# SiLU attention of 512 tokens beside the norm, turns and queries of the other 512

**Profile.** One profiled execution on the slowest core, in us unless ns is written; L12 is line 12 of the kernel. 1 busy time (PEld: TensorE's weight loads), 2 busy tenths in 40 slices (PEclk: granted clock), 3 DMA queues, 4 the chain that ended last, 5 costly groups with the idle time before them and its releaser, 6 DMA issues.

```text
span 415.4 us, 7386 instructions; the slowest of 8 cores (412.3 to 415.4 us)
## 1 busy us (share of the span) xinstructions
PE 366.6 (88%) x2882; PEld 265.8 (64%) x2892; DVE 290.0 (70%) x602; ACT 215.0 (52%) x453; POOL 114.0 (27%) x128
## 2 busy tenths in 40 slices
PE   1799999978898998997989899998989998778995
PEld 1378878745566665995435587886745555546995
DVE  5589997957777663697697869988402457874853
ACT  2377432246666560614691187624777860663630
POOL 3382010035967755320000200215513001412001
PEclk9999999999999999999999999999999999989999
DMA  7780008000000000000002000010291008400000
GB/s 198 224 260 3 0 0 254 1 2 2 2 2 2 8 2 2 3 0 30 2 2 76 2 1 2 0 25 2 55 244 54 2 4 234 146 0 0 2 2 26
DMA packets 17980, 19.44 MB, mean 47 GB/s; under 512 B 6418, under 2 KB 15293, under 8 KB 17946
## 3 DMA queue, kind: packets, MB, share of 16 engines
q1 hardware_dynamic: 16058, 16.34, 13.6%
q10 hardware_dynamic: 1888, 2.63, 2.1%
HBM read 18.71 MB, written 0.26 MB: 46 GB/s over the span
## 4 chain that ended last, share of the span: by engine, by line
PE 46%; DVE 28%; ACT 11%; POOL 6%; issue 6%; DMA 2%; SPq 0%; POOLq 0%; DVEq 0%; ACTq 0%
PE PS L433 28%; PE PS L953 4%; DVE R L1982 4%; ACT R L1626 3%; POOL R L1302 3%; PE PS L663 3%; DVE R L1996 3%; ACT R L1498 3%; DMA R<-in_xT_dram 2%; DVE nm L1884 2%; DVE st L1704 2%; PE PS L647 2%; PE PS L623 2%; POOL XT L1319 2%; DVE XT L1765 1%
## 5 line engine op out<-in xcount | busy, mean ns | idle before, releaser
L1498 ACT ACTIVATE R<-PS,nm 128x256 f32<-128x256 f32 x80 | 36.8, 474 | 27.1 <-DVE nm L1884 25.6
L1302 POOL TENSOR_TENSOR R<-R,rs 128x1024 f32<-128x1024 f32 x20 | 37.6, 1894 | 33.5 <-DVE rs L1891 33.5
L1884 DVE TENSOR_REDUCE nm<-PS 128x4 f32<-128x1024 f32 x20 | 24.4, 1225 | 16.5 <-PE PS L623 9.2
L1626 ACT ACTIVATE R<-PS 128x1024 f32<-128x1024 f32 x32 | 31.0, 1021 | 8.3 <-PE PS L953 8.3
L1901 DVE COPY R<-PS 128x512 f32<-128x512 f32 x40 | 27.3, 687 | 10.2 <-PE PS L647 10.1
L1249 POOL TENSOR_TENSOR rstd<-ve,nhalf 128x2 f32<-128x2 f32 x16 | 12.5, 784 | 75.0 <-DVE ve L1711 75.0
L663 PE MATMUL PS<-R 128*64 128x128 f32 x320 | 26.3, 285 | 3.2 <-DVE R L1901 3.1
L647 PE MATMUL PS<-ident,R 128*128 128x128 f32 x160 | 25.8, 285 | 3.7 <-POOL R L1302 3.6
L433 PE MATMUL PS<-R 128*128 128x256 f32 (+1 forms) x104 | 26.3, 400 | 1.4 <-ACT R L1513 0.7
L1257 POOL TENSOR_TENSOR rstd<-ve,nhalf 128x1 f32<-128x1 f32 (+1 forms) x8 | 5.1, 638 | 77.4 <-DVE ve L1728 77.4
L647 PEld LDWEIGHTS PS<-ident,R 128*128 128x128 f32 x160 | 16.9, 140 | 12.6 <-issue 11.3
(11 more groups left out here) (306 smaller groups left out, 918.8 us busy)
## 6 DMA issues: line engine op xcount, KB each, us to landing
R<-in_K_rwkv_dram SPq DMA_DIRECT2D x2, 1024.0 KB, 10.1
R<-in_V_rwkv_dram SPq DMA_DIRECT2D x2, 1024.0 KB, 10.9
R<-in_wqkv_l_dram SPq DMA_DIRECT2D x3, 512.0 KB, 11.2
R<-in_fside_dram SPq DMA_DIRECT2D x2, 616.0 KB, 8.0
X<-in_x_dram SPq DMA_DIRECT2D x4, 256.0 KB, 5.1
R<-in_xT_dram SPq DMA_DIRECT2D x1, 1024.0 KB, 9.8
R<-in_w_fcT_dram SPq DMA_DIRECT2D x1, 1024.0 KB, 10.2
R<-in_w_projT_dram SPq DMA_DIRECT2D x1, 1024.0 KB, 12.0
```

The source lines that it names most:

```text
L1302: pool.tensor_tensor(E[:, i % 2, h:h + 4], E[:, i % 2, h:h + 4], rs[:, i % 2, h:h + 4].unsqueeze(2).to_broadcast([P, 4, KEYS]), ALU.mult). ...
L1498: ins = act.activation(E[:, i % 2, x], s[:, e, j], ACT.Exp, bias=nm[:, i % 2, x:x + 1], accum_out=sm[:, i % 2, x:x + 1])
L1626: act.activation(Pb[:, k % PB_SLOTS].rearrange("p e k n -> p (e k n)"), s.rearrange("p b n -> p (b n)"), ACT.Exp).then_inc(S1.free, 1)
L1884: dve.tensor_reduce(nm[:, i % 2, h:h + 4].rearrange("p (j e) -> p j e", j=2), s, AXX, ALU.max, negate=True).then_inc(nm_ready, 1)
```

**Timings so far.**

- time, median of 3 runs: 416.51 us (415.47 to 417.07)
- time of the profiled execution: 417.1 us
- its span on the slowest core (core 0): 415.4 us
- spans of the 8 cores: 412.3 to 415.4 us
- mean granted TensorE clock of the cores: 0.995 to 1.000
- TensorE matmul busy: 366.6 us (88%)
- VectorE busy: 290.0 us (70%)
- ScalarE busy: 215.0 us (52%)
- GpSimd busy: 114.0 us (27%)

**Task.**

```python
def _L0_xattn_ref(query, key, value, mask, Wq, bq, Wk, bk, Wv, bv, Wo):
    # HIDDEN 256, HEADS 16, HEAD_DIM 16, SCALE = 16 ** -0.5
    q = _split_heads(query @ Wq.T + bq)
    k = _split_heads(key @ Wk.T + bk)          # key, value: 77 rows of context
    v = _split_heads(value @ Wv.T + bv)
    scores = jnp.einsum('bhqd,bhkd->bhqk', q, k) * SCALE
    scores = jnp.where(mask == 0, -1e9, scores)
    attn = jax.nn.silu(scores)
    out = jnp.einsum('bhqk,bhkd->bhqd', attn, v)
    return out.transpose(0, 2, 1, 3).reshape(B, Sq, HIDDEN) @ Wo.T

x = _layernorm(x + _L0_attn_ref(x, ...), axis=-1)
x = _layernorm(x + _L0_xattn_ref(x, ctx_1024, ctx_1024, mask, ...), axis=-1)
x = _layernorm(x + _L0_ffn_ref(x, ...), axis=-1)
```

**Change tried.** Queries of tokens 512 to 1023, and the turns of units 2 and 3, move into the loop of the SiLU attention on TensorE, ScalarE and VectorE. They use bank 7 as a ring of one bank. The head values of three of the four groups all use bank 6; the last uses bank 7. The turn of unit 1 is put between the two halves of the last output tile. The VectorE program before the loop is written out in a new order, with the low-rank preparation in two parts; the load of SiLU's table moves ahead of the first query copy; several products with zeros are dropped.

```diff
@@ -48,6 +48,8 @@
 WP = PAIRS * (T + 2)
 WD = WP // 2
 LEAD = 3
+QUERY_AT = (2, 4)
+QUERY_BY = (4, 6)
 SILU_PAIRS = ((0, 2), (4, 6), (1, 3), (5, 7))
 SILU_UNITS = NH * DC * 4
 AT_SLOTS = 6
@@ -287,7 +289,8 @@
         TR = ring("probT_bank", [bk[i] for i in (1, 2)])
         OR = ring("wout_bank", [bk[i] for i in (0, 3)])
         SS = ring("silu_bank", [PS[:, 2 * i:2 * i + 2, :] for i in range(3)])
-        SO = ring("values_bank", [bk[6], bk[7]])
+        SO = ring("values_bank", [bk[i] for i in (6, 6, 6, 7)])
+        MX = ring("mixed_bank", [bk[7]])
         S1 = ring("self_bank", [PS[:, 2 * i:2 * i + 2, :] for i in range(3)])
         O1 = ring("sout_bank", [bk[6]])
         R1 = ring("den_bank", [bk[7]])
@@ -416,6 +419,9 @@
             def total(self, q, k=None):
                 return self.job(q) if k is None else k
 
+        def turn_ring(k):
+            return MX if k in (2, 3) else V
+
         def heads(buf, i):
             return buf[:, D * i:D * i + D].rearrange("p (h d) -> p h d", h=H)
 
...
@@ -442,19 +448,25 @@
                 for _ in range(n):
                     mm(s, zeros[:, 0:P], zeros[:], start=True, stop=True)
 
-            def turn(u, src, q=V, spins=0):
-                xn[0] += 1
+            def claim_turn(q):
                 if g.claim(q):
                     pe.wait_ge(q.free, g.space(q))
-                s = g.bank(q)
-                spin(spins, s)
+                mark("turn", q)
+                return g.bank(q)
+
+            def turn_into(s, u, src, q):
+                xn[0] += 1
                 pe.wait_ge(xn_ready, xn[0])
                 for c in range(DC):
                     for j in range(2):
                         ins = pe.transpose(s[:, 256 * c + P * j:256 * c + P * j + P],
                                            src[:, 2 * u + j, P * c:P * c + P], ident[:])
                 ins.then_inc(q.full, 1)
-                mark("turn", q)
+
+            def turn(u, src, q=V, spins=0):
+                s = claim_turn(q)
+                spin(spins, s)
+                turn_into(s, u, src, q)
 
             def await_turned():
@@ -720,11 +732,14 @@
                 if u == U - 1:
                     low_rank_columns()
                     turn(0, X)
+                    turned = claim_turn(V)
                 if g.claim(V):
                     pe.wait_ge(V.free, g.space(V))
                 s = g.bank(V)
                 for j in range(2):
                     t = 2 * u + j
+                    if t == T - 1:
+                        turn_into(turned, 1, X, V)
                     accumulate(s[:, D * j:D * j + D],
                                [pair for p in range(PAIRS) for pair in split3(
                                    lambda i: (oTH, oTL)[i][:, p, P * t:P * t + P], lambda i: woP[:, i, p])], last=False)
@@ -734,26 +749,20 @@
                                      [(OHT[:, h, P * t:P * t + P], hoP[:, i, h]) for h in range(2) for i in range(2)], first=False)
                 ins.then_inc(V.full, 1)
             mark("l0", V)
-            turn(1, X)
 
             pe.wait_ge(xw0_split, 1)
 
-            for n in range(NH):
-                for m in range(DC):
-                    if n == 0 and m == DC - 1:
-                        turn(2, X)
-                        turn(3, X)
-                    if m == 0:
-                        turns = g.job(V)
-                    if g.claim(V):
-                        pe.wait_ge(V.free, g.space(V))
-                    s = g.bank(V)
-                    if n == 0 and m == 0:
-                        spin(7, s)
-                    if m == 0:
-                        pe.wait_ge(V.free, turns)
-                    accumulate(s, project(lambda i, c: xw0[:, i, c, P * m:P * m + P], lambda i, c: xh(i, c, n))).then_inc(V.full, 1)
-                    mark("q", V)
+            def query(n, m, q):
+                if g.claim(q):
+                    pe.wait_ge(q.free, g.space(q))
+                s = g.bank(q)
+                if m == 0:
+                    pe.wait_ge(q.free, g.total(q, marks["turn"][-1]))
+                accumulate(s, project(lambda i, c: xw0[:, i, c, P * m:P * m + P], lambda i, c: xh(i, c, n))).then_inc(q.full, 1)
+                mark("q", q)
+
+            for m in range(DC):
+                query(0, m, V)
             pe.wait_ge(us_ready, 1)
             for i in range(2):
                 if g.claim(A):
@@ -785,11 +794,12 @@
             def silu_out(i):
 
                 if i % 2 == 0:
-                    if g.claim(SO):
-                        pe.wait_ge(SO.free, g.space(SO))
+                    g.claim(SO)
                     slot[0] = g.bank(SO)
                     if i == SILU_UNITS // 2 - 2:
                         spin(6, slot[0])
+                    elif i:
+                        pe.wait_ge(SO.free, i // 2)
                 if i == SILU_UNITS // 2 - 1:
                     spin(3, SS.bank(2 * i - 1)[:, 0])
                 pe.wait_ge(masked, 2 * i + 2)
@@ -801,19 +811,23 @@
                 if i % 2 == 1:
                     ins.then_inc(SO.full, 1)
 
-            pe.wait_ge(V.free, g.total(V, marks["q"][DC - 1]))
-            spin(3, V.bank(g.job(V)))
+            pe.wait_ge(V.free, g.total(V, marks["q"][0]))
             pe.wait_ge(A.free, g.total(A))
             for i in range(SILU_UNITS // 2 + 2):
-                if i == 1:
-                    pe.wait_ge(V.free, g.total(V))
-                    spin(5, SO.banks[0])
-                if i == 2:
-                    spin(4, SO.banks[1])
+                if i in QUERY_BY:
+                    pe.wait_ge(MX.free, g.total(MX, marks["q"][DC + QUERY_BY.index(i)]))
+                if i == SILU_UNITS // 2 - 1:
+                    pe.wait_ge(MX.free, g.total(MX))
                 if i < SILU_UNITS // 2:
                     silu_scores(i)
+                if i == 0:
+                    pe.wait_ge(V.free, g.total(V))
+                if i < 2:
+                    turn(2 + i, X, MX)
                 if i >= 2:
                     silu_out(i - 2)
+                if i in QUERY_AT:
+                    query(1, QUERY_AT.index(i), MX)
             pe.wait_ge(SS.free, g.total(SS))
             spin(3, SS.banks[0][:, 0])
             pe.wait_ge(SO.free, g.total(SO))
...
@@ -1527,17 +1542,20 @@
             evac_T(0)
             evac_T(1)
             g.take(A)
-            for n in range(NH):
-                if n == 1:
-                    act.activation(warmed[:, 0:1], ones[:, 0:1], ACT.Silu)
-                for m in range(DC):
-                    if n == 0 and m == DC - 1:
-                        evac_T(2)
-                        evac_T(3)
-                    job = marks["q"][DC * n + m]
-                    act.wait_ge(V.full, job)
-                    act.activation(qH[:, m, NC * n:NC * n + NC], V.bank(job - 1), ACT.Identity,
-                                   bias=cols[:, 6 + m:7 + m]).then_inc(qh_ready, 1)
+            act.activation(warmed[:, 0:1], ones[:, 0:1], ACT.Silu)
+
+            def query_high(n, m, q):
+                job = marks["q"][DC * n + m]
+                act.wait_ge(q.full, job)
+                act.activation(qH[:, m, NC * n:NC * n + NC], q.bank(job - 1), ACT.Identity,
+                               bias=cols[:, 6 + m:7 + m]).then_inc(qh_ready, 1)
+
+            def heads_copy(i):
+                act.wait_ge(SO.full, g.take(SO))
+                act.activation(oTx[:, i % DC, NC * (i // DC):NC * (i // DC) + NC], g.bank(SO), ACT.Copy).then_inc(SO.free, 1)
+
+            for m in range(DC):
+                query_high(0, m, V)
             for i in range(2):
                 act.wait_ge(A.full, g.take(A))
                 act.activation(uS[0:LRK, 4 * P * i:4 * P * i + 4 * P], g.bank(A)[0:LRK], ACT.Copy).then_inc(A.free, 1)
@@ -1545,10 +1563,12 @@
             for k in range(SILU_UNITS):
                 act.wait_ge(SS.full, g.take(SS))
                 act.activation(at(k)[0:S2], g.bank(SS)[0:S2], ACT.Silu, scale=DK ** -0.5).then_inc(SS.free, 1)
-                if k in (8, 12):
-                    i = k // 4 - 2
-                    act.wait_ge(SO.full, g.take(SO))
-                    act.activation(oTx[:, i % DC, NC * (i // DC):NC * (i // DC) + NC], g.bank(SO), ACT.Copy).then_inc(SO.free, 1)
+                if k in (1, 3):
+                    evac_T(2 + k // 2)
+                if k in (5, 9):
+                    query_high(1, k // 9, MX)
+                if k in (7, 11):
+                    heads_copy(k // 4 - 1)
             evac_T(0)
             evac_T(1)
             def z_evac(n):
...
@@ -1929,23 +1950,26 @@
                 rows = slice(HT // 2 * h, HT // 2 * h + HT // 2)
                 ternary(W2P[:, rows], W2T[:, rows], sc2[:].unsqueeze(1).to_broadcast([P, HT // 2, D]), above2)
 
-            def low_rank():
+            high = uW[:, :, 0:64].rearrange("p m (b k) -> p m b k", b=2)[:, :, :, 0:RANK]
```

(62 more changed lines are left out.)

**Estimate beforehand.** The prediction took VectorE to bound the SiLU attention loop. An earlier loop start, VectorE's added work and new stalls summed as -7.5 + 2.8 + 1.3 = -3.4 us, giving 413.1 us, range 411.2 to 415.6.

**Outcome.** Faster: a run takes 0.56% less time than it did.

The changed kernel takes 413.95 us (median of 6 runs) against 416.07 us for the kernel before (6 runs beside it). The ratio of the times is 0.9944, with a 95% interval of 0.9924 to 0.9963, which is 2.3 us; between the two medians it is 2.1 us. Forecast were 3.4. In the profiled execution the spans of the eight cores are 409.9 to 411.8 us.

The account below looks back on a forecast made before the run.

Parts of the forecast that it names:

- The start of the loop: Serial stretch before the attention: splits, late queries and copies removed, first mask product at about 196 us, some 7.5 us earlier.
- VectorE's additions: In the SiLU attention loop: VectorE gets two splits of 0.64 us and two low queries of 0.75 us, costing 2.8 us.
- the bound of the loop: SiLU attention: VectorE sets the end, its sixteen mask products running nearly back to back from 203.54 us.
- TensorE's extra work fits into its idle time: In the loop: TensorE's 3.04 us of queries and about 1 us of turns fit into its idle time.
- New stalls: In the loop: the single bank makes TensorE wait for VectorE, scores queue behind; 1.3 us, mostly around the first late query.
- four interruptions at 2 us each: Slower case (0.07): each insertion in the loop empties the scores, SiLU and mask pipeline, about 2 us instead of 0.3.
- the 418.5 us: Whole kernel, slower case (0.07): pipeline interruptions and the held-back mask use up the 7.5 us; time about 418.5 us.
- a late mask: Slower case (0.07): the mask, loaded only after the last output tile, holds the first mask product back by 1 us.

Follow-up runs that it names:

- VectorE's part short and the gap filled: Changed kernel with eight products with zeros ahead of unit 3's turn and VectorE's four loop insertions cut short: loop 23.35 us, median span 409.1 us.
- TensorE's late queries short and the gap filled: Changed kernel with eight products with zeros ahead of unit 3's turn and late queries of 2 matmuls, not 6: loop 22.4 us, median span 407.85 us.

**Why the kernel gained 2.1 us and not 3.4.**

The prediction was that the changed kernel is faster, 413.1 us within 411.2 to 415.6; it measured 413.95, with 416.07 for the kernel before beside it. The direction and more than half of the gain came as forecast; one step of the way did not. In what follows the lead is the stretch from the first addition of the attention output to the first mask product, and the loop is the SiLU attention from there to VectorE's second copy of head values, both as medians of the cores. The lead went from 24.6 to 16.4 us and the loop from 19.45 to 25.3, so their sum fell by 2.35 us.

**What made it faster.** The main cause is that the first mask product comes 8.2 us earlier, and that takes both halves of the change:

| sum of lead and loop, us | late work ahead of the attention | late work in the loop |
|---|---|---|
| second turn behind the output tile | 44.05 (before) | 44.3 |
| second turn between its halves | 43.7 | 41.7 (after) |

The second turn is that of unit 1; the late work is the turns of units 2 and 3 and the queries of tokens 512 to 1023. The right column has with it all the rest of the change: the rings of banks, the dropped products with zeros in the loop, the earlier load of SiLU's table. None of these was run alone; the table load was no part of the chain of waits before. The upper right kernel keeps the seven products with zeros ahead of the first query, because without them the granted clock fell there as well and the sum was 45.75 us.

Each half alone gives a ratio that can't be told from 1 (0.9998 with the early turn alone, 1.0003 with the late work alone); both give 0.9944. The early turn alone lets the first query go, but the second one stands in TensorE's queue behind the turns of the last units, whose norm comes no earlier. The late work in the loop alone takes those turns out of the way, but the first query still waits for the turn of unit 1, and the loop takes back about 6 us. With both, the first query follows the last output product at once: between the two kernels with the late work in the loop, the early turn shortens the lead from 18.9 to 16.4 us. The Trainium skill, in "PSUM — Partial Sum Buffer" (Engine vs sequencer instructions), says that matmuls start and complete in program order; the query behind the late turns is that order seen in a trace.

In the right column the clock fell in the loop. Where it stayed at 1.00, the sums are 43.1 us above (two cores) and 40.6 below (eight products with zeros put into the gap). So the late work alone is worth about 1 us at full clock, and both halves together 3.4 us.

**The start of the loop.** The forecast was that it starts 7.5 us earlier; it was 8.2. The step holds, a little too small.

**VectorE's additions.** Forecast were 2.8 us for the four pieces that VectorE gets in the loop, two splits of late turns and two low parts of queries; the trace has 0.68 and 0.75 us for each, 2.86 us in sum. The durations hold. What they mean did not: VectorE was taken for the bound of the loop throughout, as it was in the kernel before. After the change it bounds only the first two units. At full clock the loop got 0.95 us shorter when these pieces were cut by 2.0 us, and 1.9 us shorter when TensorE's late queries were cut by 1.9 us.

**"TensorE's extra work fits into its idle time" is the step that failed.** By total it fits, but it has an order. Scores, values product and late query stand in one queue: each late query (1.6 us) and values product (1.06 us) sits ahead of the scores that ScalarE waits for, and the values product waits for ScalarE's copy out of the one bank left for head values. The chain of waits goes round this ring twice and leaves VectorE out. With the late queries at 2 matmuls in place of 6, and at full clock, the loop took 22.4 us, which is what VectorE's work alone gives (19.45 + 2.86 us). So the 1.9 us are the price of the late queries' place in the queue, for which the forecast had nothing.

**New stalls, forecast 1.3 us, measured 3.0 us** (5.85 of loop growth less 2.86). One microsecond of them is TensorE's clock, which the prediction did not have at all: TensorE stands still for 2.1 us until the one bank for turns is free, the granted clock falls to 0.50, and the next values product takes 1.94 instead of 1.06 us and the first late query 2.19 instead of 1.6. Eight products with zeros in that gap kept the clock at 1.00 and shortened the loop from 25.3 to 24.3 us. The other 2.0 us are nearly all the late queries' place in the queue (1.9 us). On VectorE these stalls show as waits, and they are where the forecast put them, mostly around the first late query: 1.8 us there, 0.6 around the second, and 0.5 more than before at the end of the loop. At that end the chain passes through nine products with zeros (1.40 and 0.75 us); no run took them out, and by the times of the last mask product they can cost at most 0.5 us.

The forecast pattern of four interruptions at 2 us each, by which the kernel would have become slower, did not come: all stalls together are 3.0 us. Nor are the 418.5 us given for it the sum of its terms: from 416.5 us, with 7.5 us gained, 2.8 us of work, 8 of stalls and 1 for a late mask, it would be 420.8 us, and 418.0 if the 8 us contain the work.

In sum the change gives 8.2 - 2.86 - 3.0 = 2.3 us by these rows, against 2.1 us between the medians and 2.3 by the ratio. That the forecast came within 1.1 us of it is in part luck: the gain of the lead was forecast 0.7 us too small and the stalls 1.7 us too small, and these misses go against each other.

**What to carry to other kernels.**

Work moved into the idle time of a loop should be priced by its place in each engine's queue, not by the engine's total idle time: ask which instruction then stands behind it, and who waits for that one. Two changes that each measure as nothing can be worth something together, when each removes one of two waits that end at nearly the same time; a 2 by 2 of kernels shows it. After such a move, look at the products with zeros again: a gap that is new may need them (here they gave 1.0 us back), and where a gap is gone they can lie on the chain of waits themselves (here at most 0.5 us, not tried by a run).

**What the runs showed of the hardware.**

- The clock did not fall on every core in the same gap of the same program. In the kernel with the late work in the loop and the turn behind the output tile, the loop took 25.4 to 25.6 us on five cores, 24.2 on two whose granted clock stayed at 1.00, and 26.4 on one. Windows of cores 5 and 6 of that run, in order:

```profile
202.00:205.00 3.00, 2.59 (x21) 1.17 (x18) 3.00 (x4) 2.12 (x3) 0.00 (x0) 1.00 0.00 0
```

```profile
202.00:205.00 3.00, 3.00 (x22) 1.04 (x20) 2.02 (x4) 1.73 (x3) 0.00 (x0) 0.50 0.00 0
```

- The filling does not hold on every core either: with VectorE's part short and the gap filled, one core of eight had a clock of 0.57 from 194 to 198 us and a loop of 25.0 us instead of 23.35; with TensorE's late queries short and the gap filled, one had 0.80 from 192 to 196 us, 0.77 from 196 to 200 us and a loop of 23.4 us instead of 22.4.
- A second place where the clock falls on some cores lies far behind the loop and changes a core's time by more than half of this gain. On core 0 of the kernel before it was 0.92 from 362 to 372 us and 0.91 from 372 to 382 us, and what follows the loop took 192.4 us, 190.9 to 191.1 on the other seven cores.
